# A value-bias row computed in four column groups of 32 partitions, stored to an internal array and read back onto all partitions

**Profiler page.** One profiled execution on the slowest core, in us unless ns is written; L12 is line 12 of the kernel. 1 busy time (PEld: TensorE's weight loads), 2 busy tenths in 40 slices (PEclk: granted clock), 3 DMA queues, 4 the chain that ended last, 5 costly groups with the idle time before them and its releaser, 6 DMA issues.

```text
span 1333.2 us, 21959 instructions; the slowest of 8 cores (1329.9 to 1333.2 us)
## 1 busy us (share of the span) xinstructions
PE 1309.6 (98%) x6238; PEld 597.1 (45%) x6238; DVE 1030.9 (77%) x1687; ACT 814.7 (61%) x1303; POOL 574.8 (43%) x413
## 2 busy tenths in 40 slices
PE   6999999999999998999999999999999999999998
PEld 3444454444444443444444444444444444444443
DVE  7466745733258898988998898898889889889884
ACT  5326634615157887676666666667667666666760
POOL 5624677548047201444444434344444444443440
PEclk9999999999999999999999999999999999999999
DMA  8996569699979893200310220130031022002003
GB/s 276 172 230 177 162 194 264 243 235 233 195 181 319 170 174 72 75 33 17 80 59 22 50 78 17 34 102 25 17 87 57 17 56 72 17 32 79 18 17 111
DMA packets 85131, 148.87 MB, mean 112 GB/s; under 512 B 40684, under 2 KB 40716, under 8 KB 85012
## 3 DMA queue, kind: packets, MB, share of 16 engines
q1 hardware_dynamic: 78100, 122.30, 31.2%
q0 software_dynamic: 6912, 25.17, 11.5%
HBM read 122.25 MB, written 41.96 MB: 123 GB/s over the span
## 4 chain that ended last, share of the span: by engine, by line
PE 86%; DVE 6%; issue 4%; ACT 2%; DMA 2%; DVEq 0%; SPq 0%; ACTq 0%; POOL 0%; POOLq 0%
PE pf L664 29%; PE pf L694 17%; PE pf L677 15%; PE pf L553 5%; PE pf L383 4%; PE pf L419 4%; PE pf L537 3%; PE pf L497 3%; PE pf L445 2%; DVE gb L1016 1%; DVE mx L836 1%; PE pf L518 1%; DVE rbits L1029 1%; DVE bn L903 1%; DMA x1scr<-xo 1%
## 5 line engine op out<-in xcount | busy, mean ns | idle before, releaser
L1429 POOL TENSOR_TENSOR gb<-gb,ga 128x512 f32<-128x512 f32 x224 | 321.4, 1435 | 477.7 <-ACT gb L1209 477.7
L1029 DVE SCALAR_TENSOR_TENSOR rbits<-ga,gb 128x512 int32<-128x512 f32 x256 | 285.5, 1115 | 0.4
L1199 ACT ACTIVATE kb<-pf,b1x 128x512 int32<-128x512 f32 x256 | 174.8, 683 | 167.8 <-PE pf L664 167.0
L677 PE MATMUL pf<-w2a,yt 128*128 128x512 bf16 x1024 | 258.1, 381 | 6.4 <-ACT yt L1217 3.4
L694 PE MATMUL pf<-w2b,yt 128*128 128x512 bf16 x1024 | 252.5, 379 | 0.1
L664 PE MATMUL pf<-z2cmA,w 128*128 128x512 bf16 x1024 | 241.9, 381 | 0.0
L664 PE MATMUL pf<-z2cmB,w 128*128 128x512 bf16 x1024 | 241.9, 379 | 0.0
L1024 DVE SCALAR_TENSOR_TENSOR gb<-rbits,gb 128x512 f32<-128x512 int32 x256 | 230.5, 900 | 0.1
L1208 ACT ACTIVATE ga<-kb 128x512 f32<-128x512 int32 x256 | 160.0, 625 | 90.7 <-DVE rbits L1029 89.7
L1209 ACT ACTIVATE gb<-kb,c 128x512 f32<-128x512 int32 x256 | 181.5, 709 | 0.0
L1006 DVE TENSOR_SCALAR rbits<-kb 128x512 int32<-128x512 int32 x256 | 111.9, 437 | 81.2 <-ACT kb L1199 79.6
(11 more groups left out here) (108 smaller groups left out, 1097.3 us busy)
## 6 DMA issues: line engine op xcount, KB each, us to landing
ring<-xs SPq DMA_DIRECT2D x48, 512.0 KB, 6.7
ring<-xt_h SPq DMA_DIRECT2D x32, 512.0 KB, 12.5
x1scr<-xo SPq DMA_DIRECT2D x32, 512.0 KB, 5.4
xh<-x1scr SPq DMA_DIRECT2D x64, 256.0 KB, 2.6
ys<-xh SPq DMA_DIRECT2D x64, 256.0 KB, 2.0
z2scr<-z2b SPq DMA_DIRECT2D x32, 256.0 KB, 3.7
w<-w_h POOLq DMA_DIRECT2D x16, 512.0 KB, 14.1
xin<-xs SPq DMA_DIRECT2D x15, 512.0 KB, 13.5
```

The lines of the kernel that those rows point to most:

```text
L677: mm = t.matmul(bank(tt), y_tile(c, ft, tt), w2[0][:, ft, :], start=(ft == 0), stop=(ft == 31))
L1029: v.scalar_tensor_tensor(out=rbits[n % 5][:], in0=ga[n % 3][:], scalar=256.0, in1=gb[n % 3][:], op0=ALU.mult, op1=ALU.add).then_inc(S["v_h ...
L1199: a.activation(out=kb[n % 3][:], in_=bank(h_bank(n)), func=AF.Identity, bias=b1x[:, n % 32:n % 32 + 1], scale=256.0).then_inc(S["a_k"], 1)
L1429: g_.tensor_tensor(out=gb[n % 3][:], in0=gb[n % 3][:], in1=ga[n % 3][:], op=ALU.subtract).then_inc(S["g_d"], 1)
```

**Starting point.**

- time, median of 3 runs: 1337.46 us
- profiled execution: time / span of the slowest core: 1334.79 us / 1333.2 us
- TensorE busy: 1309.6 us, 98% of the span
- VectorE, ScalarE, GpSimd busy: 77%, 61%, 43%
- chain that ended last: PE 86%, DVE 6%, issue 4%, ACT 2%, DMA 2%

**Task.**

```python
def _L0_attn_ref(x, norm_w, norm_b, qkv_w, qkv_b, proj_w, proj_b):   # here B*L -> 16 x 2048, D = 1024, one head
    h = (x - mu) / jnp.sqrt(var + LN_EPS) * norm_w + norm_b
    q, k, v = split(h @ qkv_w.T + qkv_b)
    # channel attention: the scores are D x D, summed over the tokens
    w = jax.nn.softmax(jnp.einsum('ncq,nck->nqk', q, k * scale), axis=2)
    a = jnp.einsum('nqk,nck->ncq', w, v)
    return a @ proj_w.T + proj_b + x

x = x + _L0_attn_ref(_layernorm(x), ...)
x = x + _L0_ffn_ref(_layernorm(x), w1, b1, w2, b2)    # 1024 -> 4096 -> 1024, quantised, piecewise-linear GELU
```

**Change tried.** The row is computed as four quarters of 256 channels, each in a column group of its own: `bvr` has 32 columns instead of 128, and quarter q goes to partitions 32q to 32q+31 of a single bank. VectorE adds the projection bias (now loaded as 128 x 256) in one operation. ScalarE's queue stores one partition of each group to the internal array `rbscr` (four stores of 1 KB) and reads the row back onto all 128 partitions of `rbb`; GpSimd waits for that read. Slot 9 of the ring falls away.

```diff
@@ -92,7 +92,7 @@
     w2_h = din("w2_h", [2, 8, 128, 2048])
     nwb_h = din("nwb_h", [128, 1024])
     nbb_h = din("nbb_h", [128, 1024])
-    pbb_h = din("pbb_h", [128, 1024])
+    pbg_h = din("pbg_h", [128, 256])
     b2b_h = din("b2b_h", [128, 1024])
     bq2_h = din("bq2_h", [2, 1024])
     bk2_h = din("bk2_h", [2, 1024])
@@ -101,6 +101,7 @@
     ident_h = din("ident_h", [128, 128], BF16)
     ys = nc.dram_tensor("ys", [T, D], F32, kind="ExternalOutput").ap()
     mscr = nc.dram_tensor("mscr", [2, TB], F32, kind="Internal").ap()
+    rbscr = nc.dram_tensor("rbscr", [2, D], F32, kind="Internal").ap()
     z2scr = nc.dram_tensor("z2scr", [T, D], BF16, kind="Internal").ap()
     x1scr = nc.dram_tensor("x1scr", [T, D], F32, kind="Internal").ap()
 
@@ -140,7 +141,7 @@
         nwb = sb("nwb", [128, 1024], F32, OFF_NW)
         rq = sb("rq", [34, 1024], BF16, OFF_ROWS)
         rk = sb("rk", [34, 1024], BF16, OFF_ROWS + 2048)
-        bvr = sb("bvr", [128, 8, 128], BF16, OFF_BVR)
+        bvr = sb("bvr", [128, 8, 32], BF16, OFF_BVR)
         mrow = [sb(f"mrow{i}", [128, 1024], F32, off)
                 for i, off in enumerate((OFF_N + 8192, OFF_ROWS, OFF_NW, OFF_N + 8192))]
         w1 = sb("w1", [128, 32, 1024], BF16, OFF_Z)
@@ -294,7 +295,7 @@
             s.dma_start(out=nbb[:], in_=nbb_h).then_inc(S["d_nbb"], 16)
             load_bias_rows()
             store_means(0)
-            s.dma_start(out=rbb[:], in_=pbb_h).then_inc(S["d_pb"], 16)
+            s.dma_start(out=rbb[:, 256:512], in_=pbg_h).then_inc(S["d_pb"], 16)
             load_mean_row(0, 0)
             for u in range(UNIT["X", 1, 6]):
                 load(u)
@@ -499,8 +500,8 @@
                     mm.then_inc(S["pe_m"], 1)
 
             def wait_n_slot(b, s):
-                if s in (8, 9):
-                    t.wait_ge(S["v_rb"], 2 * b + s - 7)
+                if s == 8:
+                    t.wait_ge(S["v_rb"], b + 1)
                 else:
                     j = s if s < 8 else s - 2
                     t.wait_ge(S["v_n"] if j % 2 else S["a_n"], 8 * b + j // 2 + 1)
@@ -520,15 +521,17 @@
                         if kt == 7:
                             mm.then_inc(S["pe_n"], 1)
                 for s in range(4, 18):
+                    if s == 9:
+                        continue
                     if s >= 8:
-                        wait_n_slot(b, s - 8)
+                        wait_n_slot(b, 1 if s == 17 else s - 8)
                     bk = ring_banks[s % 8]
-                    if s in (8, 9):
-                        if s == 8:
-                            t.wait_ge(S["v_bvr"], 8)
+                    if s == 8:
+                        t.wait_ge(S["v_bvr"], 8)
                         for kt in range(8):
-                            mm = t.matmul(bank(bk), bvr[:, kt, :], mm_[:, kt, 512 * (s - 8):512 * (s - 7)],
-                                          start=(kt == 0), stop=(kt == 7))
+                            for q in range(4):
+                                mm = t.matmul(pf[32 * q:32 * q + 32, 512 * bk:512 * bk + 256], bvr[:, kt, :],
+                                              mm_[:, kt, 256 * q:256 * (q + 1)], start=(kt == 0), stop=(kt == 7))
                         mm.then_inc(S["pe_rb"], 1)
                     else:
                         i = s if s < 8 else s - 2
@@ -856,7 +859,7 @@
                 v.tensor_tensor(out=bvs[:], in0=bvn[:], in1=bvc, op=ALU.add).then_inc(S["v_bvs"], 1)
                 v.wait_ge(S["v_bvs"], 1)
                 for j in range(8):
-                    v.tensor_scalar(out=bvr[:, j, :], in0=ident[:], scalar1=0.0, scalar2=bvs[:, j:j + 1],
+                    v.tensor_scalar(out=bvr[:, j, :], in0=ident[:, 0:32], scalar1=0.0, scalar2=bvs[:, j:j + 1],
                                     op0=ALU.mult, op1=ALU.add).then_inc(S["v_bvr"], 1)
 
             def m_evict(b, i):
@@ -875,10 +878,10 @@
 
             def rb_evict(b):
                 v.wait_ge(S["d_pb"], 16 * (b + 1))
-                for h in range(2):
-                    v.wait_ge(S["pe_rb"], 2 * b + h + 1)
-                    v.tensor_tensor(out=rbb[:, 512 * h:512 * (h + 1)], in0=bank(XB[b][h]),
-                                    in1=rbb[:, 512 * h:512 * (h + 1)], op=ALU.add).then_inc(S["v_rb"], 1)
+                v.wait_ge(S["pe_rb"], b + 1)
+                o = 512 * XB[b][0]
+                v.tensor_tensor(out=rbb[:, 0:256], in0=pf[:, o:o + 256], in1=rbb[:, 256:512],
+                                op=ALU.add).then_inc(S["v_rb"], 1)
 
             def x1_tile(b, m):
                 g = 16 * b + m
@@ -1160,6 +1163,16 @@
                              in_=bank((XB[b] + YB[b])[s % 8]), func=AF.Copy,
                              scale=nwc[:, i // 2:i // 2 + 1]).then_inc(S["a_n"], 1)
 
+            def store_row(b):
+                a.wait_ge(S["v_rb"], b + 1)
+                for q in range(4):
+                    a.dma_start(out=rbscr[b:b + 1, 256 * q:256 * (q + 1)],
+                                in_=rbb[32 * q:32 * q + 1, 0:256]).then_inc(S["d_rbst"], 16)
+
+            def spread_row(b):
+                a.wait_ge(S["d_rbst"], 64 * (b + 1))
+                a.dma_start(out=rbb[:], in_=rbscr[b].partition_broadcast(128)).then_inc(S["d_rbb"], 16)
+
             def residual(b, m):
                 g = 16 * b + m
                 u = UNIT["O", b, m]
@@ -1167,7 +1180,7 @@
                 if m == 0:
                     a.wait_ge(S["pe_n"], 16 * (b + 1))
                     a.wait_ge(S["v_a12"], b + 1)
-                    a.wait_ge(S["v_rb"], 2 * (b + 1))
+                    a.wait_ge(S["pe_rb"], b + 1)
                 if m >= 4:
                     a.wait_ge(d_x1st[g % 4], 64 * b + 16 * (m // 4))
                     a.wait_ge(S["a_z2"], g - 3)
@@ -1260,6 +1273,10 @@
                     normalise(15 + i)
             for i in range(8):
                 n_evict(0, 2 * i)
+                if i == 4:
+                    store_row(0)
+                elif i == 6:
+                    spread_row(0)
                 for g in N_TOKENS[i]:
                     std(g)
                     normalise(g - 1)
@@ -1276,6 +1293,10 @@
                 m_evict(1, i)
             for i in range(0, 16, 2):
                 n_evict(1, i)
+                if i == 8:
+                    store_row(1)
+                elif i == 12:
+                    spread_row(1)
             out_stage(1)
             hidden(1)
             normalise2(1, 31)
@@ -1383,7 +1404,7 @@
             accumulate(1, range(15))
             split_means(1)
             centre(0, 8)
-            g_.wait_ge(S["v_rb"], 2)
+            g_.wait_ge(S["d_rbb"], 16)
             add_row(0, 0)
             add_row(0, 1)
             centre(0, 9)
@@ -1405,7 +1426,7 @@
             g_.wait_ge(S["pe_s"], 16)
             for i in range(12, 16):
                 load_w1(i)
-            g_.wait_ge(S["v_rb"], 4)
+            g_.wait_ge(S["d_rbb"], 32)
             add_row(1, 0)
             add_row(1, 1)
             add_row(1, 2)
@@ -1466,7 +1487,7 @@
         wq_h=pairs(qkv_w[0:D].T), wk_h=pairs(qkv_w[D:2 * D].T), wv_h=pairs(qkv_w[2 * D:3 * D]), p_h=pairs(p.T),
         w1_h=pairs(w1.reshape(4, 2, 128, 8, 512).transpose(3, 0, 2, 1, 4)),
         w2_h=f32(w2.reshape(8, 4, 128, 2, 512).transpose(3, 0, 2, 1, 4)).reshape(2, 8, 128, 2048),
-        nwb_h=bcast(nw), nbb_h=bcast(nb), pbb_h=bcast(pb), b2b_h=bcast(b2),
+        nwb_h=bcast(nw), nbb_h=bcast(nb), pbg_h=f32(np.repeat(pb.reshape(4, 256), 32, axis=0)), b2b_h=bcast(b2),
         bq2_h=f32(np.stack([qkv_b[0:D], qkv_b[0:D]])),
         bk2_h=f32(np.stack([qkv_b[D:2 * D], np.zeros(D, np.float32)])),
         c2_h=np.array([[2048.0], [1.0]], dtype=np.float32),
```

More of the change, by code:

```diff
@@ L212, in bank16 @@
             return pf[:, 512 * i:512 * (i + 1)].bitcast(BF16)
-        names = ["d_const", "d_nwb", "d_nbb", "d_rows", "d_pb", "d_b2", "d_ms", "d_w2b", "d_half",
+        names = ["d_const", "d_nwb", "d_nbb", "d_rows", "d_pb", "d_rbst", "d_rbb", "d_b2", "d_ms", "d_w2b", "d_half",
                  "pe_g", "pe_mt", "pe_tr", "pe_t1", "pe_sum", "pe_mv", "pe_s", "pe_m", "pe_n", "pe_rb", "pe_out",
```

**Forecast.** TensorE was taken to set the time where the change acts. 5.2 us saved in the row's block, 0.7 us taken off for ScalarE: net -4.5 us, 1337.5 to 1333.0 us, range 1330.3 to 1336.9.

**After the run.** About level: a run takes 0.28% less time than it did.

The changed kernel took 1332.74 us, the kernel before 1336.4 us (medians of 12 runs each). The ratio is 0.9972, 95% interval 0.9964 to 0.9981: about 3.7 us saved, 2.5 to 4.8. The forecast was 1333.0 us, 4.5 us saved. In some executions the cores of a die show a lower granted clock (0.86 to 0.97 in 3 of these 12) and the time is longer; the medians here are of all executions, every ratio and every mean over several executions is of the others alone.

What follows compares the result with a forecast made beforehand.

Steps and rivals of the forecast that it cites:

- TensorE sets the time in the value products: After the value products the chain is one unbroken TensorE run, so whatever TensorE saves there should reach the end.
- a foursome that the kernel had already: Rows L431 and L434: four matmuls start within 0.02 us, the next 0.21 us later; 256 columns should need 0.11 us.
- 5.2 us: Row's block in both halves: 3.45 us becomes 0.9 us, saving 2.6 us a time, 5.2 us in all.
- 0.7 us: Given back: ScalarE's five transfers and store wait could hold up the last normalised tiles and the sum behind them.
- 5.8 us assumed: Broadcast read of the row: a 512 KB load lands in 5.8 us.
- the data should be in time: VectorE has the row at about 160.7 us, GpSimd first adds it at 175.0 us; store and read should fit between.

Runs made afterwards that it cites:

- plain-load base: The kernel before with its 64 transposing feed-forward loads replaced by plain loads of the same size; ratio 0.9998 against the kernel before, median 1336.21 us.

**Why the prediction was right, and which terms were off.**

**What bounds the kernel there.** The prediction said that TensorE sets the time in the value products and that what it saves there reaches the end. This was right, and it is the main cause of the result: the row's block fell from 3.45 to 0.99 us, twice, and the kernel became 3.7 us faster (2.5 to 4.8). The cause was isolated, in kernels with plain loads for the feed-forward part: with the same 32 matmuls, the same narrow weights, one bank, one eviction, store and read, but all on one column group, the block took 3.60 us and the kernel was as slow as before (ratio 1.0003). Put on four groups, one group after the other, the block took 2.34 us and the ratio was 0.9985; with the groups taken by turns as well, 0.99 us and 0.9965. So it is the running of four groups at once that saves, not the narrower weights, the bank or the dropped slot.

**The size of the saving.** The prediction read it from a foursome that the kernel had already: four 512-column matmuls with two columns of weights each, started within 0.02 us, the next four 0.21 us later. Halved for 256 columns that made 0.9 us for the block and 2.6 us saved a time. Measured are 0.99 us for the block and another 0.09 us just ahead of it, so 2.37 us saved a time; 5.2 us should have been 4.7. The foursomes followed at about 0.11 us as read; what the forecast left out is about 0.2 us a time at the ends of the block, half of it before the first matmul. The Trainium skill says under "TensorEngine Tiling (Array Packing)", Key Properties, that changing the tiling mode drains TensorE; the trace agrees as far as it goes, with the 0.09 us ahead of the block and some 0.1 us beyond eight foursomes in it, and on the one-group kernel with the same 0.09 us ahead and 3.60 us where 32 steps of 0.109 us make 3.49. It shows no drain by itself. The Trainium skill, under "TensorE: Matmul & The Clock Gate", Measured speedup vs the span model, has 2.38 times for three column tiles; four gave 3.6 times here (3.60 to 0.99 us).

**What is given back in the first half.** The prediction took off 0.7 us, for ScalarE issuing five transfers and waiting for its store while the normalised tiles of the next sequence are due. That did not happen. From the end of the row block to the first output matmul it is 22.94 us on the cores after, 22.93 before (mean-row and channel-sum matmuls included). The transfers were issued beside ScalarE's work. The read-back landed 9.1 to 10.0 us after its issue, against 5.8 us assumed, and GpSimd's first addition waited 0.2 to 0.9 us for it, which reached nobody. Core 0 after:

```profile
173.91 4.66 POOL L1383 TENSOR_TENSOR xo<-xo,rbb 128x1024 f32<-128x1024 f32 x2 [0.21 <-DMA rbb<-rbscr]
...
175.66 3.61 PE L556 MATMUL pf<-nn,zt 128*128 128x512 bf16 x16
```

**What is given back in the second half.** Here the step failed that looked only at the first half: "the data should be in time". In the second half the row left VectorE at 359.9 us on core 0 and its stores were issued from 361.4 to 362.6 us, while the DMA engines still worked off the transposing loads of the feed-forward part. The DMA view of 358 to 378 us:

```profile
rbb<-rbscr ACTq DMA_DIRECT2D x1, 512.0 KB, 7.8
z2cmA<-z2scr SPq DMA_TRANSPOSE x5, 5.2
rbscr<-rbb ACTq DMA_DIRECT2D x4, 1.0 KB
```

Stores and read took 14.9 us together, the row was 2.5 us late for the first residual tile, and TensorE lost 1.05 us on that core. On three other cores it was 0.1 to 0.9 us late and TensorE never waited for it at the first tiles; but on core 2, 0.9 us late, TensorE waited near 401 us and the output stage took 57.4 us, as it did on no core where the row was in time. With plain loads in place of the transposing ones the read took 3.5 to 5.4 us and the row was in time everywhere; that the transposing loads make the difference is likely, but the weight loads end in the same stretch, and neither was moved alone.

**Where the rest went.** TensorE gained 4.7 us and the kernel 3.7, so about 1.0 us is missing by the times, with an interval of -0.1 to 2.2. The spans averaged over the eight cores say less is missing: 1332.4 us in 36 executions of the kernel before, 1327.9 us in 9 of the changed one, 4.5 us saved (4.0 to 4.9). These are from different sessions, but the kernel before gave 1332.5 and 1332.3 us in two of them. Part of what was given back is in the output stage of the second half: 0.33 us more than before in the mean of the cores, and with plain loads 0.35 to 0.43 us more, with or without store and read-back. With one column group, where TensorE comes no earlier, it was 0.05 us more. The stage ends on a chain of stores, residual and VectorE that the profile before showed already, and a TensorE that comes 5 us earlier waits for it; in the changed kernel itself the 0.33 us come from the two cores with a late row and a long stage. The cores of one profile differ by 1.2 to 2.8 us in this stage, so neither reading is more than likely. With plain loads, leaving store and read-back out did not show in the time (0.9962 against 0.9965), though up to about 1 us is not excluded.

The feed-forward part is 0.8 us longer in the mean, but its length differs by 4 us from core to core in the kernel before as well. TensorE waits at its start for the second weights and the first activations, on some cores long enough that the granted clock falls. Core 7 after, with a wait of 3.48 us before 448.47, windows from 444 us (length, TensorE busy, matmuls, clock, DMA share and GB/s):

```profile
444.00:448.00 4.00, 0.99 (x5) 0.91 0.92 131
448.00:452.00 4.00, 3.53 (x9) 0.50 1.08 207
452.00:456.00 4.00, 4.00 (x16) 0.73 1.06 182
```

Before, core 1 showed the same after a wait of 2.95 us:

```profile
448.00:452.00 4.00, 1.88 (x9) 1.00 1.00 137
452.00:456.00 4.00, 3.17 (x9) 0.57 1.09 153
```

The waits of TensorE over the whole of core 1 before, and of core 0 after:

```profile
PE pf L677 <- ACT yt L1217: 3.4, 2, 3.1
PE pf L677 <- DMA w2a<-w_h: 3.0, 1, 3.0
...
PE pf L553 <- DVE xo L888: 0.3, 1, 0.3
```

```profile
PE pf L680 <- ACT yt L1230: 5.4, 4, 3.0
PE pf L556 <- DVE xo L891: 2.3, 3, 1.1
PE pf L680 <- DMA w2a<-w_h: 1.8, 1, 1.8
```

Most of the 0.8 us is probably the luck of these two profiles. The profiled execution of the kernel before was a quick one, 1331.6 us in the mean of its cores against 1332.4 us in the 36 executions; that of the changed kernel was an ordinary one, 1328.1 against 1327.9 us. And 4.7 us less 0.33 us for the output stage make 4.4 us, about the 4.5 us found. A small addition is not excluded: the same stretch was 897.9 us with the plain-load base, 898.4 us with the changed kernel and plain loads, 898.0 us without store and read-back.

**The sum.** The prediction was 5.2 us saved, 0.7 given back. The runs show 4.7 saved, and 0.2 to 1.0 given back, by the spans and by the times, in another place than it named. So the 0.7 has the right size by luck: its reason did not occur. That 1333.0 us came within 0.3 us of the measured 1332.74 is luck too: the forecast started from 1337.5 us, 1.1 us above the kernel before as measured with it, and took off 0.8 us too much.

**What to carry to other kernels.**

A matmul that computes one row, or few, can be cut by columns over the four column groups, and the foursomes must be interleaved: the same 32 matmuls took 0.99 us with the group as the inner loop, 2.34 us group after group, and 3.60 us in one group. The result then lies in quarters on different partitions, and bringing it to all of them costs a store and a read, here 10 to 16 us from the first store's issue to the read's landing, free only where the first user is that far away; ask what else the DMA engines are doing at that moment, in every half of the batch. What TensorE saves ahead of a stage that waits for stores or weights can come back in part, here probably 0.3 to 0.4 us of 4.7 in the output stage. To see tenths of a microsecond, average the spans of all cores over the executions: the slowest core of each execution moves by more than that.

**What the runs showed of the hardware that was not expected.**

Matmuls of different column groups overlapped even when eight of one group came before the next: 32 of them took 2.34 us, 0.073 us each, where full-width matmuls of 256 columns follow each other at 0.109 us (32 of them in 3.49 us) and the one-group block needed 0.112 us each. A window of 0.1 us held 8 of them there:

```profile
153.90:154.00 0.10, 0.10 (x8) 1.00 0.21 82
```

and 3 in the one-group kernel:

```profile
155.00:155.10 0.10, 0.10 (x3) 1.00 1.29 532
```

Going from full-width matmuls to matmuls of 32 columns and back cost about 0.2 us: the first narrow one started 0.09 us late in every changed kernel, with four groups or one, and the block took 0.1 us more than its steps.

Four stores of 1 KB took 7.0 us to land in the second half on core 0 and 8.0 us on core 2, while the transposing and weight loads were in flight.
